# Moving misc steps behind the scores, and the norm, gate and key-bound steps to later slots, in a fused cross-attention and expert-FFN kernel

## What was changed

Misc steps of odd slots go behind the scores (TensorE) and behind the mask add (VectorE); those of even slots stay ahead. The up units of the first half of the experts move two slots later, as does the first Gelu block (24 to 26). Norm moves from slot 14 to 15, its transpose from 16 to 18, the gate from 18 to 19, choice one later, combination from 24 to 25, its transpose from 26 to 28, the b2 product from 28 to 30. Key projections move from 17, 19, 21, 23 to 16, 17, 20, 22; the largest-key steps from 19 to 25 to 27 to 31; bound and shift from 26 and 32 to 32 and 34. `DVE_FROM` 4 gives ScalarE the second up unit of all 8 experts in place of 6. The computation of `values_in` moves unchanged for the normal path (the exact path is not run with these data).

```diff
-UP_SLOTS = [17, 17, 19, 19, 21, 21, 23, 23]
-GELU_SLOTS = [24, 54]
+UP_SLOTS = [19, 19, 21, 21, 23, 23, 25, 25]
+GELU_SLOTS = [26, 54]
...
-DVE_FROM = 2
-CHOOSE_SLOTS = [20, 21]
-KEY_SLOTS = [19, 22, 23, 25]
-BOUND_SLOT = 26
-NORM_SLOT = 14
-COMBINE_SLOT = 24
-MIXED_SLOTS = [27, 27, 29, 29, 31, 33, 33, 35, 35, 37, 37, 39, 39, 41, 43, 45]
+DVE_FROM = 4
+CHOOSE_SLOTS = [21, 22]
+KEY_SLOTS = [27, 29, 30, 31]
+BOUND_SLOT = 32
+NORM_SLOT = 15
+COMBINE_SLOT = 25
+MIXED_SLOTS = [27, 27, 29, 31, 31, 33, 33, 35, 35, 37, 39, 39, 41, 43, 45, 47]
...
-              (15, "ctxT", 1, 3), (16, "xnT", -1, 0), (17, "kT", 1, 0), (18, "gate", -1, 0), (19, "kT", 1, 1),
-              (20, "oT", 0, 0), (21, "kT", 1, 2), (23, "kT", 1, 3), (26, "combT", -1, 0), (28, "b2", -1, 0),
-              (32, "shift", 1, 0), (34, "oT", 0, 1), (42, "maskT", 1, 0), (44, "maskT", 1, 1), (46, "maskT", 1, 2),
+              (15, "ctxT", 1, 3), (16, "kT", 1, 0), (17, "kT", 1, 1), (18, "xnT", -1, 0), (19, "gate", -1, 0),
+              (20, "kT", 1, 2), (21, "oT", 0, 0), (22, "kT", 1, 3), (28, "combT", -1, 0), (30, "b2", -1, 0),
+              (34, "shift", 1, 0), (35, "oT", 0, 1), (42, "maskT", 1, 0), (44, "maskT", 1, 1), (46, "maskT", 1, 2),
...
-                        for step in at_slot[b, slot]:
-                            misc_step(*step)
+                        if slot % 2 == 0:
+                            for step in at_slot[b, slot]:
+                                misc_step(*step)
                         if exact and slot % NCH == 0:
                             largest(b, slot // NCH)
                         scores(b, slot // NCH, slot % NCH)
+                        if slot % 2 == 1:
+                            for step in at_slot[b, slot]:
+                                misc_step(*step)
```

More of the change, by code:

```diff
@@ L141, in layer @@
     UNITS, DOWNS = len(order), per_batch["down"]
[L144 to L154, removed]
     with ExitStack() as ctx:
@@ L262, in attempt @@
             turn = BUFFERS - 2
+            ahead = AHEAD - 2 if exact else AHEAD
+            values_in, given = {}, 0
+            for g in range(0, B * SLOTS, 2):
+                due = max(given, g - ahead + 1)
+                ends = [n for n in range(given, due) if n % NCH == NCH - 1]
+                due = ends[0] + 1 if ends else due
+                values_in[g] = range(given, due)
+                given = due
+            values_left = range(given, B * SLOTS)
+            taken_at = {g + 1: n // NCH for g, tiles in values_in.items() for n in tiles if n % NCH == NCH - 1}
             steps = list(before)
```

## The computation

```python
qh, kh, vh = (_split_heads(t) for t in (layernorm(x) @ Wq + bq, ctx @ Wk + bk, ctx @ Wv + bv))
scores = jnp.einsum('bhqd,bhkd->bhqk', qh, kh) / jnp.sqrt(128.) + mask * -1e9
x = x + merge_heads(softmax(scores) @ vh) @ Wo + bo
xn = layernorm(x)
gate_scores = l2norm(xn @ Wp.T) @ l2norm(sim_matrix).T / temperature
comb = scatter(softmax(top_k(gate_scores, 2)))           # [b, s, 8 experts]
h = gelu(einsum('bsd,edf->ebsf', xn, W1) + b1)
out = x + einsum('ebsd,bse->bsd', einsum('ebsf,efd->ebsd', h, W2) + b2, comb)
```

## Where the time went without the edit

| | us |
|---|---|
| median of 3 runs | 474.73 (474.04 to 479.7) |
| profiled execution | 476.36 |
| its span | 474.7 |
| TensorE matmul busy | 396.0 (83%) |
| VectorE busy | 368.4 (78%) |
| ScalarE busy | 309.5 (65%) |
| mask add (VectorE, L1109), x208 | 248.7, 1.217 each |
| exponential (ScalarE, L831), x208 | 210.4, 1.052 each |
| up unit evicted by VectorE (L1178), x40 | 26.9, 0.686 each |
| up unit evicted by ScalarE (L840), x48, two for a unit | 20.1, 0.470 each |

### Its profile

The page is one execution under the profiler, slowest core; times in us unless marked ns, Lnnn a source line. Parts: engine busy times, 40 slices in busy tenths (PEclk is TensorE's granted clock), DMA queues, the critical chain, the costliest instruction groups (busy, mean ns, idle before and its releaser), DMA issues.

```text
span 474.7 us, 9551 instructions
## 1 busy us (share of the span) xinstructions
PE 396.0 (83%) x3686; PEld 224.4 (47%) x3686; DVE 368.4 (78%) x590; ACT 309.5 (65%) x382; POOL 122.6 (26%) x221
## 2 busy tenths in 40 slices
PE   0816698688888979999998979999979799988793
PEld 0505332223443536654663536545635465356683
DVE  3394589879999797898976989898888788955432
ACT  1402487768877786678975796598947966873250
POOL 9279999380000018200000137000001000001000
PEclk9967579769999988999998989999989799999998
DMA  7023754924535000333340001134300000000000
GB/s 220 0 44 59 205 96 90 365 63 113 117 62 119 1 0 2 62 109 76 59 103 28 1 1 22 35 80 80 69 16 1 1 1 1 2 0 13 0 1 18
DMA packets 27697, 27.78 MB, mean 59 GB/s; under 512 B 6022, under 2 KB 21756, under 8 KB 27644
## 3 DMA queue, kind: packets, MB, share of 16 engines
q1 hardware_dynamic: 22492, 24.58, 21.1%
q0 software_dynamic: 3072, 1.59, 1.8%
q10 hardware_dynamic: 2080, 0.93, 0.7%
HBM read 15.04 MB, written 0.52 MB: 33 GB/s over the span
## 4 chain that ended last, share of the span: by engine, by line
PE 64%; DVE 19%; issue 8%; ACT 3%; POOL 2%; SPq 2%; DMA 1%; DVEq 0%; POOLq 0%; ACTq 0%
PE pv L716 17%; PE ffn L747 13%; PE score L665 10%; PE ffn L737 10%; DVE tiles L1109 9%; PE misc L600 3%; PE misc L584 2%; POOL kstack L461 2%; PE misc L591 2%; DVE kmax L927 1%; DVE hid L1178 1%; SPq L394 1%; PE misc L580 1%; SPq L403 1%; PE score L584 1%
## 5 line engine op out<-in xcount | busy, mean ns | idle before, releaser
L1109 DVE TENSOR_TENSOR tiles<-score,maskT 128x1024 f32<-128x1024 f32 (+1 forms) x208 | 248.7, 1217 | 28.6 <-PE score L665 16.9
L831 ACT ACTIVATE tiles<-tiles 128x1024 f32<-128x1024 f32 (+1 forms) x208 | 210.4, 1052 | 30.7 <-DVE tiles L1109 29.0
L716 PE MATMUL pv<-tiles,vals 128*9 128x256 f32 (+1 forms) x1664 | 117.7, 404 | 0.1
L665 PE MATMUL score<-qstack,kstack 51*128 51x256 bf16 (+1 forms) x832 | 86.0, 291 | 9.7 <-DVE tiles L1109 9.3
L747 PE MATMUL ffn<-w,hid 128*128 128x128 f32 x512 | 68.7, 287 | 2.1 <-DVE xs L1195 1.3
L737 PE MATMUL ffn<-xn2T,w 128*128 128x256 f32 x256 | 67.0, 398 | 1.6 <-DVE hid L1178 1.5
L747 PEld LDWEIGHTS ffn<-w,hid 128*128 128x128 f32 x512 | 63.2, 198 | 8.9 <-issue 5.8
L665 PEld LDWEIGHTS score<-qstack,kstack 51*128 51x128 bf16 (+1 forms) x832 | 25.7, 98 | 77.0 <-issue 38.9
L716 PEld LDWEIGHTS pv<-tiles,vals 128*9 128x9 f32 (+1 forms) x1664 | 36.4, 92 | 49.1 <-issue 24.9
L535 POOL TENSOR_TENSOR rstd<-var_eps,minus_half 128x2 f32<-128x2 f32 x4 | 2.8, 707 | 212.2 <-DVE var_eps L1029 212.2
L518 POOL DMA_DIRECT2D qstack<-hid x96 | 52.3, 554 | 11.9 <-DVE hid L962 11.9
(11 more groups left out here) (162 smaller groups left out, 280.0 us busy)
## 6 DMA issues: line engine op xcount, KB each, us to landing
mask_nat<-in_mask_Bx1xSxS_ff_dram SPq DMA_DIRECT2D x24, 256.0 KB, 3.3
kstack<-kpart SPq DMA_DIRECT2D x64, 75.0 KB
kstack<-kpart SPq DMA_DIRECT2D x64, 50.0 KB
ctx_nat<-in_ctx_dram SPq DMA_DIRECT2D x4, 768.0 KB
w<-in_L_ffn_W_dram SPq DMA_DIRECT2D x1, 2048.0 KB, 8.6
kstack<-kpart SPq DMA_DIRECT2D x64, 25.0 KB
qstack<-hid POOLq DMA_DIRECT2D x96, 16.0 KB, 2.3
xs<-in_x_dram ACTq DMA_DIRECT2D x1, 512.0 KB, 7.3
```

What stands on the lines that cost most here:

```text
L665: last = nc.tensor.matmul(to[0:k, a * BANK + j * S:a * BANK + (j + 1) * S], kstack[rt, pair, ch * P:ch * P + k], qstack[rt, b, pair], star ...
L716: last = nc.tensor.matmul(pv[32 * j:32 * j + HD + 1, 0:S], vals[0:k, ch, 4 * hg + j, :], tiles[0:k, g % NB, at:at + S], start=(ch == 0), s ...
L831: nc.scalar.activation(tiles[0:k, g % NB, :], tiles[0:k, g % NB, :], ACT.Exp).then_inc(exp_done, 1)
L1109: return nc.vector.tensor_tensor(tiles[0:k, buffer, :].rearrange("p (h s) -> p h s", h=4), scores[0:k, :].rearrange("p (h s) -> p h s", h= ...
```

## A guess before measuring

TensorE and VectorE were taken to bound the kernel together. Per batch 2.4 + 4 - 2.5, about 3.9 us, gave about 11 us for three batches: 464 us, range 457 to 472.

## Measured

Run time went up by 3.6%.

The changed kernel takes 492.73 us (median, 488.04 to 494.73) against 474.65 us in the runs beside it: ratio 1.0358, 95% interval 1.0315 to 1.04. It is slower by 17 to 18 us. The profiled execution took 493.9 us, with a span of 492.3.

A forecast was written before the change was run, and what follows sets the result against it.

The forecast's parts named there:

- its 3.7 us less there: Two evictions and the put-off largest-key steps leave VectorE's dense stretch: some 3.7 us less ahead of the combination.
- Norm: Transpose of the normalised rows waits 1.47 us, key projection behind takes 2.08 against 1.13: about 2.4 us gained.
- Combination: Transpose of the gate's combination waits 3.16 us for VectorE, operations behind it slow too: about 4 us gained.
- Gelu: Before the first down unit, table load (1.28 us) and first Gelu (about 1 us) cost TensorE about 2.5 us.
- The sum for a batch: Each batch: 2.4 + 4 - 2.5, about 3.9 us gained; for three batches about 11 us.
- The first batch: Gain in the first batch and the tail: nearly nothing.
- The slower side named in the prediction: Gelu block delays exponentials, downs 4 us more in three batches, norm's 2.4 us lost: about 485 us; chance slower 0.05.

## Afterwards

### Why the prediction of 464 us was wrong

**The main cause, missed.** The kernel became slower, 492.73 us against 474.65, because moving the key bound (`ub`, which VectorE works out from the largest key) from slot 26 to 32 delayed a chain that ends in mask loads. GpSimd splits the keys into their bf16 parts only after the bound; the sync queue issues the stacked keys only after the split, and in the same queue the fourth to seventh mask of the next batch stand behind them. TensorE, at slot 48, waited 9.83, 5.39 and 4.23 us for the fourth mask, 19.45 us in all, and ran at a granted clock of 0.67 to 0.88 over 14 us around each wait. With the largest-key steps, the bound and the shift alone put back into their old slots the kernel took 473.36 us (before: 476.32 on that chip); with these steps alone put late in the old kernel it took 492.02; with the bound late but five mask buffers, so that those masks are loaded ahead of the keys, it took 469.87.

**The step that failed.** The prediction counted the put-off largest-key steps only as work moved off VectorE's dense stretch (a part of its 3.7 us less there) and took their new place to be free. It priced the steps themselves, not what they release. The profile before had the sign: GpSimd's split waited for `ub` (23.0 us of idle time), so the bound was the last input of the split, and the first batch had only 0.55 us to spare between that chain and slot 48. The gain that it saw in the move was there: with these steps alone put late in the old kernel, the combination's transpose waited 1.71 us in the second batch instead of 3.15. It was small beside the loss.

**Norm, expected gain 2.4 us a batch: gone as described, mostly given back.** The wait of the norm's transpose (1.47 us) and the half-speed key projection behind it (2.08 us) vanished; it takes 1.12 us now. But the third context transpose, which shares the one misc bank with the output projection, now waits 1.01 us for VectorE to evict that, and the norm's transpose waits 0.78 us for ScalarE to evict the key projection ahead of it.

**Combination, expected gain 4 us a batch: the wait was right, the rest was not.** Its transpose waited 3.16 us before and does not wait now. The slow operations behind it, the other part of the 4 us, stayed: they now stand behind the Gelu wait, and the values of two tiles there take 1.79 us (1.82 before).

**Gelu, expected cost 2.5 us a batch: right in place and in the length of the wait.** The first down unit waits 2.66 to 2.70 us for the first Gelu, behind a table load of 1.28 us. The Trainium skill ("ScalarE: Activation LUTs", What ACT_TABLE_LOAD costs) gives about 1283 ns for the load itself, and the trace agrees with 1.28 us. With the bound put back, the two down units behind that wait took 3.65, 3.50 and 2.02 us in the three batches; before, behind the combination's wait, they took 3.23, 2.05 and 3.33. So the change moved the slow stretch and did not remove it.

**The sum for a batch, 3.9 us expected.** With the bound put back, the kernel takes 340.2 us from the first scores of the second batch (130.40) to its end, the kernel before 346.7 us (from 127.99). That is 6.5 us for three batches, 2.2 us a batch, where 11 were expected. The sign was right, the size a little over half. How it is shared among the batches depends on where they are cut: from one first down unit to the next the gain is 2.8 and 2.0 us, from the scores of slot 28 to the next ones 1.6 and 4.9.

**The first batch, expected near nothing.** Even with the bound put back, it ends 2.4 us later than before (the first scores of the second batch at 130.40 us against 127.99). TensorE reaches slot 48 sooner, where the old kernel had almost nothing to spare, and waits 3.37 us for the mask.

**The slower side named in the prediction** was a Gelu block that delays exponentials and down units, about 485 us; its own terms (4 us more and 2.4 us not returning, against 3.9 us gained, in three batches) give about 482. The kernel did get slower, but not by this: the Gelu wait of 2.7 us stays when the bound is put back, and the loss does not.

### What to carry to other kernels

A step that is moved later is priced by what waits for it, through other engines and down each queue in program order, and not only by its own time; here some 2.6 us of VectorE work carried a chain of 28 us. Before such a move, measure how long ahead of its use the last transfer of the chain is free to start (0.55 us in the first batch here, 8.3 us in the second), and compare that with the move. Where loads that need nothing stand in a queue behind transfers that wait for work, a few more buffers can take them out from behind it: here two more took the changed kernel from 492.73 to 469.87 us, a part of it by an earlier start.

### What the runs showed of the hardware

How long a transfer held the issuing queue did not follow its size. In the changed kernel the 12 stacked-key transfers (25 to 75 KB each) took 8.69 us of the sync queue and the 6 shift transfers (4 KB each) 4.07 us, about 0.7 us each, while a 256 KB mask load held it for 0.47 us (the median of the mask loads) and was there some 3 us after its issue. So 13.9 of the 28.7 us from the split's start to the late mask (8.69, 0.44, 0.71 and 4.07) are issue time. The Trainium skill ("DMA: Bandwidth & Descriptors", Issuing engines are not separate DMA queues) says that starting transfers from several engines saves only the sequencer's time to initiate them, which it calls usually small beside the transfer. For a mask load the trace agrees (0.47 us of some 3 us), but here 20 issues stood in a row, and their time added up; how long the small transfers themselves took, no run shows. That the masks would come earlier from another engine's queue was not tried.
